# Routing weights of a dense 64-expert layer spread by DMA instead of by matmuls, with silu in place in PSUM

**Profile.** One profiled execution on the slowest core, in us unless ns is written; L12 is line 12 of the kernel. 1 busy time (PEld: TensorE's weight loads), 2 busy tenths in 40 slices (PEclk: granted clock), 3 DMA queues, 4 the chain that ended last, 5 costly groups with the idle time before them and its releaser, 6 DMA issues.

```text
span 683.6 us, 10562 instructions
## 1 busy us (share of the span) xinstructions
PE 609.6 (89%) x2872; PEld 487.3 (71%) x2872; DVE 557.7 (82%) x1128; ACT 440.8 (64%) x839; POOL 412.1 (60%) x397
## 2 busy tenths in 40 slices
PE   0268999899997999979998899979999799998996
PEld 0256887678875888758876788758887588766885
DVE  5878969979688878979699896897878896897753
ACT  1848557865667648675577756676476755777544
POOL 8257655855548665467466655396554774666573
PEclk9779999989999999989999999989999999998999
DMA  5300100001000010000000010000100000010000
GB/s 206 108 0 1 32 1 1 16 0 32 1 1 16 0 32 1 16 0 15 18 1 17 0 32 2 1 15 2 31 1 18 14 1 2 0 32 0 2 1 15
DMA packets 14680, 11.78 MB, mean 17 GB/s; under 512 B 992, under 2 KB 13472, under 8 KB 14624
## 3 DMA queue, kind: packets, MB, share of 16 engines
q1 hardware_dynamic: 13968, 10.88, 5.1%
q10 hardware_dynamic: 656, 0.24, 0.2%
HBM read 9.02 MB, written 2.10 MB: 16 GB/s over the span
## 4 chain that ended last, share of the span: by engine, by line
PE 40%; POOL 27%; issue 25%; DVE 5%; ACT 2%; POOLq 0%; ACTq 0%; DVEq 0%
POOL pl L359 13%; PE bank L992 8%; PE bank L993 8%; PE bank L994 8%; POOL spread_hi L485 5%; PE bank L1131 5%; POOL spread_lo L485 5%; PE bank L1095 3%; POOL yg L520 1%; DVE x_tok L737 1%; PE bank L1099 1%; PE bank L1104 1%; PE bank L1063 1%; PE bank L1058 1%; PE bank L1049 1%
## 5 line engine op out<-in xcount | busy, mean ns | idle before, releaser
L928 DVE TENSOR_TENSOR prod<-hid,bank 128x512 f32<-128x512 f32 x256 | 172.4, 675 | 51.8 <-ACT hid L665 42.0
L359 POOL TENSOR_TENSOR pl<-prod,ph 128x512 fp32r<-128x512 f32 x112 | 149.8, 1346 | 86.9 <-ACT ph L674 77.4
L665 ACT ACTIVATE hid<-bank 128x512 f32<-128x512 f32 x256 | 151.7, 597 | 35.8 <-PE bank L994 34.0
L674 ACT ACTIVATE ph<-prod 128x512 fp32r<-128x512 f32 x224 | 140.5, 630 | 40.9 <-DVE prod L928 22.0
L359 DVE TENSOR_TENSOR pl<-prod,ph 128x512 fp32r<-128x512 f32 (+1 forms) x152 | 131.2, 867 | 3.1 <-ACT ph L674 1.5
L992 PE MATMUL bank<-pl,dn_hi 128*128 128x512 f32 (+1 forms) x264 | 108.2, 410 | 21.5 <-POOL pl L359 16.5
L992 PE MATMUL bank<-xl,up_hi 128*128 128x512 f32 (+1 forms) x264 | 116.1, 440 | 0.1
L994 PE MATMUL bank<-xh,up_hi 128*128 128x512 f32 (+1 forms) x264 | 107.1, 406 | 0.0
L993 PE MATMUL bank<-xh,up_lo 128*128 128x512 f32 (+1 forms) x264 | 106.6, 404 | 0.0
L993 PE MATMUL bank<-ph,dn_lo 128*128 128x512 f32 (+1 forms) x264 | 105.0, 398 | 0.0
L1131 PE MATMUL bank<-CW,stair 128*128 128x512 f32 x256 | 104.2, 412 | 0.8
(11 more groups left out here) (150 smaller groups left out, 1038.1 us busy)
## 6 DMA issues: line engine op xcount, KB each, us to landing
x_tok<-x SPq DMA_DIRECT2D x8, 256.0 KB, 3.0
x_res<-x SPq DMA_DIRECT2D x8, 256.0 KB, 3.3
out<-S SPq DMA_DIRECT2D x8, 256.0 KB, 2.3
decay<-w_up SPq DMA_DIRECT2D x2, 512.0 KB, 8.0
decay<-w_down SPq DMA_DIRECT2D x2, 512.0 KB, 5.0
xc<-w_up SPq DMA_DIRECT2D x1, 512.0 KB, 9.5
hid<-w_up SPq DMA_DIRECT2D x1, 512.0 KB, 10.1
prod<-w_down SPq DMA_DIRECT2D x1, 512.0 KB, 10.8
```

Source lines behind the costliest of these rows:

```text
L359: eng.tensor_tensor(pl[0:n, p % DEPTH, :], prod[0:n, p % DEPTH, :], ph[0:n, p % DEPTH, :].bitcast(F32), ALU.subtract).then_inc(low_ready[l ...
L665: act.activation(hid[:, p % HIDS, :], bank[U_BANK[p % len(U_BANK)]][:, :], ACT.Silu).then_inc(u_read.sem, 1)
L674: act.activation(ph[0:n, p % DEPTH, :], prod[0:n, p % DEPTH, :], ACT.Copy).then_inc(high_ready["act"].sem, 1)
L928: dve.tensor_tensor(prod[:, p % DEPTH, :], hid[:, p % HIDS, :], bank[C_BANK[p % len(C_BANK)]][:, :], ALU.mult)\
```

**Starting point.**

| | before |
|---|---|
| median of 3 runs | 685.78 us (685.16 to 686.75) |
| profiled execution | 685.4 us, span 683.6 us |
| PE (TensorE matmul) busy | 609.6 us, 89% |
| DVE (VectorE) busy | 557.7 us, 82% |
| ACT (ScalarE) busy | 440.8 us, 64% |
| POOL (GpSimd) busy | 412.1 us, 60% |
| granted TensorE clock, mean | 0.959 |
| DMA | 11.78 MB, mean 17 GB/s |

**Computes.**

```python
xn = _layernorm(x)                       # x: (8, 512, 128)
s = _L0_attn_ref(xn, ...)                # projection, causal conv of 4 taps, chunked scan, RMS norm, W_out
# experts: E = 64, F = 64, D = 128
shared = silu(xf @ Ws_up) @ Ws_down
aff = xf @ centroids.T
_, idx = top_k(aff + expert_biases, 8)
w = sigmoid(take_along_axis(aff, idx, axis=1))
w = w / (sum(w, axis=-1, keepdims=True) + 1e-08)
cw = zeros((T, E)).at[arange(T)[:, None], idx].add(w)
h = silu(einsum('td,edf->etf', xf, W_up))
routed = einsum('etd,te->td', einsum('etf,efd->etd', h, W_down), cw)
out = x + s * silu(shared + routed)
```

**Modification.** The 32 spreading matmuls of a sequence, the `stair` matrix and the split of the weights in two parts go. The normalised weights of a sequence are transposed to rows by two PE transposes, copied to SBUF (`cws`), and stored in DRAM by two DMAs of 128 KB in all. For each two pairs (a block) one DMA then reads the rows back with a broadcast, 4 KB for each of 128 partitions, 512 KB in all, into one of four buffers `cwb`. There are 16 such reads per sequence, on the queue of SyncE, which also does loads and stores of the sequences. An expert is paired with the one 32 further on, and the hidden values of the two are interleaved, so that one broadcast pattern gives the tile; the host reorders the weights for that. Silu writes over its own bank of PSUM, VectorE multiplies bank and `cwb`, and up products have four banks (3 to 6) and are issued three slots ahead, after `prod` of four pairs earlier. `sz` gets two halves, the residual load moves, and the entry of the next sequence comes 1 to 4 slots earlier.

```diff
...
-HIDS = 3
+BLOCKS = 4
...
         later = sb("later", [P, P], F32R)
-        stair = sb("stair", [P, E, F], F32R)
         minus_half = sb("minus_half", [P, J])
-        CW = sb("CW", [P, 2, T], F32R)
+        cws = sb("cws", [P, J // 2, P])
+        cwb = sb("cwb", [P, BLOCKS, 2, T])
         S = sb("S", [P, J * D])
...
         xh, xl = sb("xh", [P, 2, T], F32R), sb("xl", [P, 2, T], F32R)
-        sz = sb("sz", [P, J, DI])
+        sz = sb("sz", [P, 2, J, DI])
         btd = sb("btd", [P, J, BTD])
...
         wsum, wrec = sb("wsum", [P, J]), sb("wrec", [P, J])
-        cw_cat = sb("cw_cat", [P, J, 2, E])
         smask = sb("smask", [P, 2, P])
...
-        hid, prod = sb("hid", [P, HIDS, T]), sb("prod", [P, DEPTH, T])
+        spare, prod = sb("spare", [P, 2, T]), sb("prod", [P, DEPTH, T])
         ph, pl = sb("ph", [P, DEPTH, T], F32R), sb("pl", [P, DEPTH, T], F32R)
...
         bank = [ctx.enter_context(nc.psum_tensor(f"bank{i}", [P, 512], F32)) for i in range(8)]
-        U_BANK, C_BANK, Y_BANK = (3, 4), (5, 6), 7
-        C_LEAD = 2
+        U_BANK, RING_BANK, Y_BANK = (3, 4, 5, 6), (0, 1, 2), 7
+        U_LEAD = 3
...
                 "score": [7, 10, 14, 19], "y": [12, 15, 19, 22], "delta": [12, 15, 19], "ygt": [17, 19, 22, 25],
-                "outp": [19, 22, 24, 30], "xnt": [15], "tok": [20, 21, 21, 23], "cwt": [33]}
+                "outp": [19, 22, 24, 30], "xnt": [15], "tok": [19, 20, 20, 21], "cwt": [29]}
...
         WHEN = {"taps": [2, 3, 4, 4, 3, 5], "xc": [5, 7], "spread": [0, 1, 3, 4], "decay": [6], "stats": [12],
-                "xn": [15], "xl": [16], "dt": [24], "dt_exp": [25], "dt_rest": [32], "route": [24, 25],
-                "sigmoid": [24, 26, 27, 28, 29, 29, 30, 30]}
+                "xn": [15], "xl": [16], "dt": [22], "dt_exp": [23], "dt_rest": [31], "route": [22, 23],
+                "sigmoid": [23, 24, 25, 26, 27, 27, 28]}
...
         def bank_of(name, k=0):
-            return bank[place[name, k] % RING]
+            return bank[RING_BANK[place[name, k] % RING]]
...
         grown_ready, decay_ready = signal("decay_from_start_ready", 1), signal("decay_ready", J)
-        da_step, cw_part = signal("da_step_done", 3), signal("cw_part_done", 2)
+        da_step = signal("da_step_done", 3)
         biased_ready, top8_ready = signal("biased_ready", 1), signal("top8_ready", J)
         replaced_ready = signal("replaced_ready", J)
-        affexp_ready, route_step = signal("affinity_exp_ready", 1), signal("route_step_done", J + 8)
+        affexp_ready, route_step = signal("affinity_exp_ready", 1), signal("route_step_done", J + 7)
         cw_kept = signal("cw_kept", 1)
+        cw_stored = signal("cw_stored_in_dram", 2 * 16)
+        cwb_landed = [sem(f"weights_of_block_{i}_landed") for i in range(BLOCKS)]
         smask_ready, mix_ready = signal("masked_scores_ready", J), signal("mix_ready", J)
...
         u_filled, u_read = signal("up_in_psum", NQ), signal("hidden_ready", NQ)
-        c_filled = signal("weights_in_psum", NP)
         prod_ready = signal("weighted_hidden_ready", NP)
...
+        def half(tile, b):
+            return tile[:, b % 2, :, :]
         def apart(eng):
...
-                fin_step.wait_previous(sp, b)
-                sp.dma_start(x_res[:, :, :], dram_at(x_view, b)).then_inc(xres_landed, 16)
                 fin_step.wait(sp, b)
...
+            def load_residual(b):
+                sp.dma_start(x_res[:, :, :], dram_at(x_view, b)).then_inc(xres_landed, 16)
+            def store_weights(b):
+                cw_kept.wait(sp, b)
+                kept = cw_rows[bass.ds(b % 2, 1), :, :].rearrange("a e (k j t) -> (a j) e k t", k=J // 2, j=2)
+                for j in range(2):
+                    sp.dma_start(kept[j], cws[j * E:(j + 1) * E, :, :]).then_inc(cw_stored.sem, 16)
+                cw_stored.wait(sp, b)
+            def spread_weights(b, blocks):
+                for i in blocks:
+                    if i >= BLOCKS:
+                        prod_ready.wait(sp, b, 2 * (i - BLOCKS) + 1)
+                    else:
+                        prod_ready.wait_previous(sp, b, 2 * (i - BLOCKS) + 1 + NP)
+                    kept = cw_rows[bass.ds(b % 2, 1), :, :].rearrange("a (h q) t -> (a h) q t", h=2)
+                    pairs = kept[:, 2 * i:2 * i + 2, :].rearrange("h q t -> h (q t)")
+                    sp.dma_start(cwb[:, i % BLOCKS, :, :].rearrange("p q t -> p (q t)"),
+                                 pairs.unsqueeze(0).to_broadcast([F, 2, 2 * T])).then_inc(cwb_landed[i % BLOCKS], 16)
+            def window(b, done, following, loading):
+                spread_weights(b, range(BLOCKS, BLOCKS + 2))
+                if done is not None:
+                    finish(done)
+                load_residual(b)
+                spread_weights(b, range(BLOCKS + 2, 11))
+                if loading is not None:
+                    load(loading)
+                spread_weights(b, range(11, NP // 2))
+                if following is not None:
+                    store_weights(following)
+                    spread_weights(following, range(BLOCKS))
+            cw_stored.start(sp)
             load(0)
...
             load(1)
-            for b in range(NB - 2):
-                load(b + 2)
-                finish(b)
-            finish(NB - 2)
+            store_weights(0)
+            spread_weights(0, range(BLOCKS))
+            for b in range(NB):
+                window(b, b - 1 if b else None, b + 1 if b + 1 < NB else None, b + 2 if b + 2 < NB else None)
             finish(NB - 1)
...
-            pool.memset(stair[:, :, :].rearrange("p e f -> p (e f)").bitcast(F32), 0.0).then_inc(s_stair, 1)
-            def make_stair(n):
-                pool.wait_ge(s_stair, n + 1)
-                pool.affine_select(out=stair[:, :, :], in_=stair[:, :, :].bitcast(F32), compare_op=ALU.not_equal,
-                                   fill=1.0, base=-n * E, pattern=[[-1, E], [0, F]], channel_multiplier=1)\
-                    .then_inc(s_stair, 1)
             def enter(b):
...
                     sz_ready.wait(pool, b, j)
-                    pool.tensor_tensor(yg[:, q, :], y[:, q, :], sz[:, j, :], ALU.mult).then_inc(yg_ready.sem, 1)
+                    pool.tensor_tensor(yg[:, q, :], y[:, q, :], half(sz, b)[:, j, :], ALU.mult).then_inc(yg_ready.sem, 1)
                     if j + 2 < J:
...
             mixer.advance(max(WHEN["stats"][0], WHEN["xn"][0]))
-            make_stair(0)
-            make_stair(1)
             mixer.advance(LAST)
...
                     ps = bank_of("tok", j)
-                    yg_ready.wait_previous(act, b, j)
-                    act.activation(sz[:, j, :], ps[:, 0:DI], ACT.Silu).then_inc(sz_ready.sem, 1)
+                    if not first(b):
+                        yg_ready.wait_previous(act, b - 1, j)
+                    act.activation(half(sz, b)[:, j, :], ps[:, 0:DI], ACT.Silu).then_inc(sz_ready.sem, 1)
                     route_step.wait_previous(act, b)
...
                 filled["cwt"].wait(act, b)
-                if not first(b):
-                    gate_ready.wait_previous(act, b - 1)
-                act.activation(at(CW, b), bank_of("cwt")[:, :], ACT.Copy).then_inc(cw_kept.sem, 1)
+                cw_stored.wait_previous(act, b)
+                act.activation(cws[:, :, :].rearrange("p k t -> p (k t)"), bank_of("cwt")[:, 0:J // 2 * P], ACT.Copy)\
+                    .then_inc(cw_kept.sem, 1)
...
                 if p < NP:
-                    after(prod_ready, act, b, p - HIDS)
-                    act.activation(hid[:, p % HIDS, :], bank[U_BANK[p % len(U_BANK)]][:, :], ACT.Silu).then_inc(u_read.sem, 1)
+                    hid = bank[U_BANK[p % len(U_BANK)]]
+                    act.activation(hid[:, :], hid[:, :], ACT.Silu).then_inc(u_read.sem, 1)
                 else:
...
                         .then_inc(route_step.sem, 1)
-                    yield WHEN["sigmoid"][3 + J]
-                    route_step.wait(dve, b, J + 6)
-                    filled["cwt"].wait_previous(dve, b)
-                    dve.tensor_copy(cw_cat[:, :, 0, :].bitcast(F32R), sig[:, :, :]).then_inc(cw_part.sem, 1)
-                    cw_part.wait(dve, b, 0)
-                    dve.tensor_tensor(cw_cat[:, :, 1, :], sig[:, :, :], cw_cat[:, :, 0, :], ALU.subtract).then_inc(cw_part.sem, 1)
-                    cw_part.wait(dve, b, 1)
-                    dve.sem_inc(route_step.sem, 1)
...
                 u_read.wait(dve, b, p)
-                c_filled.wait(dve, b, p)
+                i = p // 2
+                if p % 2 == 0:
+                    dve.wait_ge(cwb_landed[i % BLOCKS], b * (NP // 2 // BLOCKS * 16) + 16 * (i // BLOCKS + 1))
                 after_low(dve, b, p)
-                dve.tensor_tensor(prod[:, p % DEPTH, :], hid[:, p % HIDS, :], bank[C_BANK[p % len(C_BANK)]][:, :], ALU.mult)\
+                dve.tensor_tensor(prod[:, p % DEPTH, :], bank[U_BANK[p % len(U_BANK)]][:, :], cwb[:, i % BLOCKS, p % 2, :],
```

(48 more changed lines are left out.)

**Estimate beforehand.** TensorE was taken to set the pace; afterwards TensorE and VectorE need 67 to 68 us of a 74 us period. 685.8 - 46 (loop) - 4 (start) + 4 (turns) = 640 us, range 624 to 660 in 8 cases of 10.

**Effect.** The edit cost 2.8% of the run time.

The changed kernel takes 705.62 us (median of 4 runs, 703.05 to 705.89) against 685.86 us before: 2.8% slower, ratio 1.028 (95% interval 1.025 to 1.031). The forecast was 640 us.

What follows compares the result with a forecast made beforehand.

Steps and rivals of the forecast that it cites:

- two small steps: VectorE, per sequence: keeps its multiplications at the same size, loses only two small steps, stays at about 67 us.
- room for the way through DRAM: At each turn: the copy starts 3.5 us before the first multiplication; earlier slots widen this for store and broadcast read.
- 46 us to the spreading matmuls: Whole loop: 32 matmuls of 0.23 us go per sequence, 7.4 us; 5.5 to 6 us gained each, 46 over eight.
- TensorE's 75.5 us of 80: Steady stretch: TensorE sets the pace, busy 75.5 us of 80, and comes down to about 68 us.
- A loss of 0.5 us per turn: Turn between sequences: a store and a broadcast read must fit in; 0.5 us lost per turn, 4 us in all.
- 4 us of gain: Start: norm steps of 8.5 us beside `stair` work, which goes, against the new way through DRAM; 4 us gained on balance.
- Reads under 105 GB/s: Broadcast reads: at 95 GB/s each sequence waits 88 us for weights, about 750 us; slower by any way: 0.07.

**Why the prediction was wrong.**

**The main cause.** The kernel is slower because the change runs VectorE's time-step chain (some 3 us of small operations for the next sequence) one slot earlier, at slot 31 instead of 32, ahead of the last two low parts of each sequence, and TensorE waits for these. With that one number put back in the changed kernel it took 668.0 us instead of 705.6; with it moved alone in the kernel before that took 721.1 us instead of 685.9. It costs 5.3 us in each period of 83.8 us. TensorE waits 2.9 us at the turn between two sequences and then runs at half clock for 3.4 to 6.8 us. With twelve matmuls that nobody reads, which kept it busy through the same wait, the changed kernel took 694.0 us and its period was 82.0 us: so 1.8 of the 5.3 us are the clock, and the other 3.5 come with the wait.

**The step that failed first: what the change moves.** The prediction counted what the change takes from VectorE ("two small steps") and the earlier slots of the entry only as room for the way through DRAM. It did not ask, for each number that moved in the tables, what then runs ahead of what on an engine that works in order, so the moved chain stands in its sum at nothing; it measured 37.6 us. The chain costs VectorE the same 3 us in both places. At slot 32, which the loop never reaches, it fell into time that nobody waited for.

**The sign of the rest was right, the size was not.** The prediction gave 46 us to the spreading matmuls, 5.5 to 6 us of the 7.4 us per sequence that they hold TensorE, and put the period at 74 us. With these matmuls left out of the kernel before it took 660.8 us, 25.3 us or 3.2 us per sequence less. All of the change but the moved chain makes the kernel 17.8 us faster (668.0 against 685.9), with a period of 78.5 us; with one more matmul per pair added to that kernel it took 681.7 us, 1.7 us per sequence more. So without the chain, too, the time would have come out 28 us above the forecast and outside its range. TensorE's 75.5 us of 80 is an average. In the first ten slots of a sequence it is busy 16.1 of 19.8 us and a shorter list only idles longer; in the next ten VectorE, at 21.9 of 24.6 us, is nearly as full.

**What takes some of it back.** The changed kernel with the chain put back takes 7.2 us more than the kernel before without its spreading matmuls (668.0 against 660.8), though its first multiplication comes 3.5 us earlier. The bytes of the reads are not it: with an eighth of them the time was the same. The likeliest account is that the way through DRAM is paid for either by the earlier entry of the next sequence or at the turn. With the chain put back and the entry early, the 32 multiplications of a sequence take 71.9 us and the turn 6.6; with the entry as late as before, they take 70.0 us and the turn 8.7, of which 3.0 are a wait for the first read; the kernel before without its spreading matmuls takes 71.4 and 6.0. No run takes the way through DRAM away and leaves the rest, so this is not shown. Untested too is silu in place, by which an up product waits for the multiplication of four pairs earlier. TensorE sits idle ahead of its up products for that, 0.1 us in the kernel before and 20.0 us in the changed one:

```profile
L992 PE MATMUL bank<-xl,up_hi 128*128 128x512 f32 (+1 forms) x264 | 116.1, 440 | 0.1
L1016 PE MATMUL bank<-xl,up_hi 128*128 128x512 f32 (+1 forms) x264 | 123.0, 466 | 20.0 <-DVE prod L951 20.0
```

Whether these waits cost time stays open. Silu itself costs no more (583 ns against 597), and issuing the up products two slots ahead gives 666.6 us where three give 668.0.

**The turn.** A loss of 0.5 us per turn to the way through DRAM was allowed, 4 us in all. In the changed kernel the late turn hid it (no turn waits for a read). With the chain put back the first multiplication of a sequence waits 0.9 us for its read at each of the seven turns. That is nearly twice the allowance, but it cost nothing that shows: with an eighth of the bytes these seven waits were gone, and the kernel took 667.3 us instead of 668.0.

**The start.** 4 us of gain were counted, 3.0 measured: the first multiplication starts at 41.7 us and not at 44.7. The four norm steps fell from 8.5 us to 1.1 once GpSimd had no `stair` work, as argued, and the way through DRAM took 7.0 us (34.7 to 41.7).

**The rival that did not come.** Reads under 105 GB/s were the way given for a slower kernel, at 750 us. A read of 512 KB lands in 4.1 us, 128 GB/s for that one alone, and no turn of the changed kernel waited for one. The kernel was slower by a way the prediction had not named.

**What to carry to other kernels.**

Where engines work through ordered lists, read every moved number of a schedule as a change of order: write down what now runs ahead of what, and who waits for the second. Small work with no one waiting for it is free only as long as it stays behind the last thing that another engine needs. An average of 94% busy is no pace; take the work away in the slots where it lies, and count only those where that engine is full and the next one is not. And a wait seen in a trace is not yet a cost: the waits for the reads at the turns went away and the time stayed.

**What the runs showed of the hardware.**

- TensorE's clock can fall around a single wait of 2.9 us: after 2.86 us idle the matmuls of 512 columns start 0.43 us apart instead of 0.23 (at one turn looked at closely, from the fourth matmul behind the wait on), and the granted clock is 0.50 for 3.4 us at two turns of the changed kernel and for 6.8 us at five. The kernel before and the one with the chain put back have one such spell per sequence, 3.4 or 6.8 us long, after TensorE waited 2.2 and 2.5 us for a low part of GpSimd. The length of the wait alone does not decide it: with the chain at slot 32 and the other slots as before, TensorE idled 2.3 to 2.6 us at six turns, waiting for VectorE's first multiplication, which waited for its read, and the clock stayed full there. The wait at one of these turns, and the engines over the 10 us around it (granted clock 1.00, the third number from the end):

```profile
196.93 0.50 PE L1016 MATMUL bank<-xl,up_hi 128*128 128x512 f32 x1 [2.64 <-DVE prod L951]
...
190.00:200.00 10.00, 7.36 (x32) 5.33 (x32) 6.56 (x21) 4.17 (x8) 2.45 (x2) 1.00 0.67 232
```

  The Trainium skill, TensorE: Matmul & The Clock Gate, section "Wait — 56ns, not 53.3ns?", gives two levels, 1.2 and 2.4 GHz, and start-to-start times at 512 columns of 0.427 and 0.216 us. The slower spacing here agrees, the faster one is 0.01 us longer.
- Matmuls that nobody reads can pay for themselves: 96 of them, placed in the wait, made the kernel 11.6 us faster. The same kind spread over the loop, one ahead of each up product, made it 12.0 us slower.
- GpSimd can hold up VectorE for as long as one of its instructions lasts. In the kernel before, four norm steps of 128x128 took 8.50 us beside two selects of 128x4096 on GpSimd; in the changed kernel, without the selects, 1.12 us. Two of the four took 4.00 and 4.08 us, each begun 0.1 us behind a select of 4.1 us and ended with it; the other two took 0.34 us as without. One such pair in the kernel before, then all four steps in the changed kernel:

```profile
9.32 4.07 POOL L464 TENSOR_SCALAR_AFFINE_SELECT stair<-stair 128x4096 fp32r<-128x4096 f32 x1
9.46 4.00 DVE L737 TENSOR_SCALAR x_tok<-x_tok,mv,rstd 128x128 f32<-128x128 f32 x1 [2.38 <-POOL rstd L475]
...
8.43 1.12 DVE L767 TENSOR_SCALAR x_tok<-x_tok,mv,rstd 128x128 f32<-128x128 f32 x4 [1.69 <-POOL rstd L506]
```

  The Trainium skill, GPSIMD Engine Reference, section "Specifications", says that GpSimd shares its interfaces to SBUF with VectorE and names kinds of VectorE instructions that contend. The trace agrees that the two engines contend; no run shows of which kind this step is.
- A broadcast read of 512 KB from two rows in DRAM to 128 partitions (4 KB to each) lands in 4.1 us, one of 256 KB in 3.7 and one of 64 KB in 3.1. 8.4 MB per sequence beside all engines at work cost them nothing that could be measured (668.0 us against 667.3 with an eighth of the bytes).
